# Two graph and expert layers: the adjacency filter moved, the second layer begun in units of two tiles, the last combination shared

### Which function is being tuned?

```python
def _L0_gnn_ref(x, adj, w):
    A = adj + jnp.eye(adj.shape[0])
    d_isqrt = jax.lax.rsqrt(jnp.sum(A, axis=1))
    h = jnp.matmul(A * d_isqrt[:, None] * d_isqrt[None, :], x)
    return jax.nn.elu(jnp.matmul(h, w))

# _L0_ffn_ref: 16 experts of width 256, each token goes to its best 2;
#   relu(x @ w1 + b1) @ w2 + b2, weighted by a softmax over the two, y = x + moe,
#   layer norm of y with gamma and beta
def _L1_gnn_ref(h, adj, simlar, W_proj, b_proj, W_gcn, b_gcn):
    filt = jnp.tanh(adj * simlar) * (adj > 0)          # simlar is adj
    ...                                                # the 350 largest of each row are kept
    h2 = jnp.tanh(h @ W_proj + b_proj)
    return jax.nn.relu(new_adj @ (h2 @ W_gcn) + b_gcn)

# _L1_ffn_ref: 16 experts, best 2; (silu(x @ w1) * (x @ w2)) @ w3, weighted

x = x + _L0_gnn_ref(_layernorm(x), adj, L0_gnn_w)
x = x + _L0_ffn_ref(_layernorm(x), ...)
x = x + _L1_gnn_ref(_layernorm(x), adj, adj, L1_gnn_W_proj, ...)
x = x + _L1_ffn_ref(_layernorm(x), ...)
```

### What does the change do?

- Filter: 12 early pieces of two tiles by 512 columns on ScalarE, spread by hand between its routing steps of layer 0 (three passes each: relu, square, tanh); 40 pieces of one tile by 512 columns in the slot loop; none behind it.
- Second layer: units of two tiles instead of groups of four. The residual itself is transposed and projected with weights from which the mean over their rows is taken out (`centre`), and the layer norm's scale is applied behind the projection, with the bias, on VectorE. The aggregation takes tanh's output; `gcn_w` is applied behind the aggregation, in `to_token_major`.
- `expert_out` is laid out by partition, so that a token load is contiguous in each partition; layer 0's load is 8 transfers instead of 4.
- TensorE's routing steps have other places among the products, in both layers; VectorE and ScalarE take their routing steps in another order.
- Last combination: groups 2 and 3 on TensorE, by matrices with the token weights on the diagonal (`mix`), which ScalarE builds in slots 12 to 19; groups 0 and 1 on VectorE as before.

```diff
-    FIRST_LEFT = 5
+    BY_PE = (2, 3)
+    MIX_FROM = 12
+    FIRST_LEFT = 2
-    EARLY_PIECES, LATE_PIECES = 6, 8
-    FILTER_FROM, FILTER_TO = DOWN, MAIN - 1
+    FILTER_FROM, FILTER_TO = 2, MAIN
     LOOP_PIECES = FILTER_TO - FILTER_FROM
+    EARLY_PIECES = (NT * NG - LOOP_PIECES) // 2
...
+                by_row = expert_out.rearrange("(p t k) d -> p t (k d)", p=P, k=K)
+                n = UT if l == 0 else GT
+                for g in range(NU) if l == 0 else (2, 0, 3, 1):
+                    sp.dma_start(tok[l][:, g * n:(g + 1) * n, :, :].rearrange("p t k d -> p t (k d)"),
+                                 by_row[:, g * n:(g + 1) * n, :]).then_inc(tok_in[l][g], 16)
...
+            def after_aggregation0():          # ScalarE
+                aggregated_out(0, 0)
+                elu_halves(0, 0)
+                aggregated_out(0, 1)
+                elu_halves(0, 1)
+                tokens_out(0, 0)
+                xnT_out(0, 0)
+                some_filter(2)
+                tokens_out(0, 1)
+                xnT_out(0, 1)
+                aggregated_out(0, 2)
+                elu_halves(0, 2)
+                some_filter(6)
+                tokens_out(0, 2)
+                xnT_out(0, 2)
+                some_filter(2)
+                aggregated_out(0, 3)
+                elu_halves(0, 3)
+                some_filter(4)
+                tokens_out(0, 3)
+                xnT_out(0, 3)
+                some_filter(4)
+                weights_exp(0)
+                some_filter(3 * EARLY_PIECES)
...
-            for k in range(PIECES - LATE_PIECES, PIECES):
-                filter_piece(k, piece(k))
...
+            for u in range(NU):                # ScalarE
+                act.wait_ge(x2_turned, u + 1)
+                nc.scalar.copy(wide[:, u % 2, 0:UW], bank[4 + u % 2][:, 0:UW]).then_inc(x2T_ready, 1)
+                act.wait_ge(proj_scaled, u + 1)
+                nc.scalar.activation(xagg[:, u * UT:(u + 1) * UT, :],
+                                     hbuf[:, u % 2, :].rearrange("p (t d) -> p t d", t=UT),
+                                     ACT.Tanh).then_inc(h2_ready, 1)
...
+                residual_group(l, 0)           # VectorE
+                residual_group(l, 1)
+                route_group(l, 0)
+                if l == 0:
+                    route_group(l, 1)
+                    residual_group(l, 2)
+                else:
+                    residual_group(l, 2)
+                    route_group(l, 1)
+                route_group(l, 2)
+                residual_group(l, 3)
+                route_group(l, 3)
...
+            for u in range(NU):                # VectorE
+                combine(0, u, u, UT, xagg)
+                unit_stats(xagg, u, mix_stats)
+                for t in range(u * UT, (u + 1) * UT):
                     steps.inc(V.scalar_tensor_tensor(out=xagg[:, t, :], in0=xagg[:, t, :], scalar=mv[:, t, 0:1],
                                                      in1=gamma[:], op0=ALU.subtract, op1=ALU.mult))
+                if u >= 1:
+                    scaled_projection(u - 1)
+                steps.wait()
+                dve.wait_ge(mix_scale, u + 1)
...
+                unit_stats(xres, u, x2_stats)
...
             graph_layer_end(0, [
-                (7, to_token_major, 0), (11, to_token_major, 1), (17, turn_tokens, 0), (19, gate_logits, 0),
-                (21, to_token_major, 2), (22, count_ranks, 0), (25, turn_tokens, 1), (26, gate_logits, 1),
-                (30, count_ranks, 1), (31, turn_tokens, 2), (32, gate_logits, 2), (34, count_ranks, 2)])
+                (5, to_token_major, 0), (9, to_token_major, 1), (15, turn_tokens, 0), (16, gate_logits, 0),
+                (19, count_ranks, 0), (20, turn_tokens, 1), (22, gate_logits, 1), (23, to_token_major, 2),
+                (25, count_ranks, 1), (34, turn_tokens, 2), (36, gate_logits, 2)])
...
+            for u in range(NU):                # TensorE
+                pe.wait_ge(x2_ready, u + 1)
...
+                for b in range(UT):
+                    last = T.transpose(bank[4 + u % 2][:, b * P:(b + 1) * P], xres[:, u * UT + b, :], ident[:])
+                last.then_inc(x2_turned, 1)
+                if u >= 1:
+                    unit_in(u - 1)
...
+                    some_products(BESIDE_TURN)      # 1
+                pe.wait_ge(x2T_ready, u + 1)
...
+                for b in range(UT):
+                    last = T.matmul(bank[6 + u % 2][:, b * P:(b + 1) * P], wide[:, u % 2, b * P:(b + 1) * P], proj_w[:],
+                                    start=True, stop=True)
+                last.then_inc(proj_done, 1)
+                if u >= 1:
+                    some_products(BESIDE_PROJ)      # 4
+            unit_in(NU - 1)
+
             graph_layer_end(1, [
-                (6, to_token_major, 0), (10, to_token_major, 1), (12, turn_tokens, 0), (13, gate_logits, 0),
-                (16, count_ranks, 0), (18, to_token_major, 2), (18, turn_tokens, 1), (19, gate_logits, 1)])
+                (3, to_token_major, 0), (5, to_token_major, 1), (10, turn_tokens, 0), (11, gate_logits, 0),
+                (14, count_ranks, 0), (14, to_token_major, 2), (15, turn_tokens, 1), (16, gate_logits, 1),
+                (18, count_ranks, 1), (21, turn_tokens, 2), (22, gate_logits, 2)])
             slots(1)
+            pe.wait_ge(mix_built, K * GT * len(BY_PE))
...
+            for n, g in enumerate(BY_PE):
+                pe.wait_ge(tok_in[1][g], 16)
                 for b in range(GT):
+                    for k in range(K):
+                        last = T.matmul(bank[n][:, b * P:(b + 1) * P], mix[:, g * GT + b, k, :],
+                                        tok[1][:, g * GT + b, k, :], start=False,
+                                        stop=(b == GT - 1 and k == K - 1))
+                last.then_inc(mixed, 1)
```

More of the change, by code:

```diff
@@ L57, in gnn_moe_gnn_moe_kernel @@
     GW = GT * P
+    UT = 2
+    NU = NT // UT
+    UW = UT * P
+    BESIDE_TURN, BESIDE_PROJ = 1, 4
     K = 2
@@ L638, in xnT_out, with early_pieces @@
                 nc.scalar.copy(xnT[g % 2], bank[6 + g % 2][:]).then_inc(xnT_ready[l], 1)
[L640 to L651, removed]
+            def early_pieces():
+                done = 0
+                for first in range(0, EARLY_PIECES, 2):
+                    both = (first, first + 1)
+                    for n, f in enumerate((ACT.Relu, ACT.Square, ACT.Tanh)):
+                        for k in both:
+                            if n == 0:
+                                act.wait_ge(agg_done[0], 2 * k // NT + 1)
+                            else:
+                                act.wait_ge(early_filter, done - 1)
+                            ins = nc.scalar.activation(piece(k), piece(k), f)
+                            if n < 2:
+                                ins.then_inc(early_filter, 1)
+                                done += 1
+                            else:
+                                ins.then_inc(filtered, 1)
+                                done += k == first
+                            yield
+                    done -= 1
@@ L656, in filter_piece, with after_aggregation1 @@
+            def after_aggregation1():
+                aggregated_out(1, 0)
+                aggregated_out(1, 1)
+                tokens_out(1, 0)
+                xnT_out(1, 0)
+                tokens_out(1, 1)
+                aggregated_out(1, 2)
+                xnT_out(1, 1)
+                tokens_out(1, 2)
+                xnT_out(1, 2)
+                aggregated_out(1, 3)
+                tokens_out(1, 3)
+                xnT_out(1, 3)
+                weights_exp(1)
             def filter_piece(k, a):
@@ new lines, in scaled_projection @@
+            def scaled_projection(u):
+                dve.wait_ge(proj_done, u + 1)
+                dve.wait_ge(x2_scale, u + 1)
+                if u >= 2:
+                    dve.wait_ge(h2_ready, u - 1)
+                for i in range(UT):
+                    last = V.scalar_tensor_tensor(out=hbuf[:, u % 2, i * D:(i + 1) * D],
+                                                  in0=bank[6 + u % 2][:, i * D:(i + 1) * D],
+                                                  scalar=rstd[:, u * UT + i:u * UT + i + 1], in1=proj_b[:],
+                                                  op0=ALU.mult, op1=ALU.add)
+                    if i < UT - 1:
+                        steps.inc(last)
+                last.then_inc(proj_scaled, 1)
@@ L1267, in graph_layer_end @@
                 else:
-                    for g in range(NG):
-                        tiles = range(NT - (2 * GT if g >= 2 else GT), NT)
-                        todo += [(lambda go=go, last=j == NT - 1: go().then_inc(agg_done[1], 1) if last else go())
-                                 for j, go in zip(tiles, products(g, tiles, 0, NT - 1))]
+                    todo = [product1(i, j) for i, j in sorted(todo1)]
                 def until(n):
@@ L1406, in _, with product1, go @@
```

(12 more changed lines are left out.)

258 lines of the change are left out of this document (123 added, 135 removed).

### Where does the old version spend its time?

One profiled execution on the slowest core, in us unless ns is written; L12 is line 12 of the kernel. 1 busy time (PEld: TensorE's weight loads), 2 busy tenths in 40 slices (PEclk: granted clock), 3 DMA queues, 4 the chain that ended last, 5 costly groups with the idle time before them and its releaser, 6 DMA issues. The chain is left out here.

```text
span 453.4 us, 6819 instructions
## 1 busy us (share of the span) xinstructions
PE 305.1 (67%) x1687; PEld 222.8 (49%) x1688; DVE 277.4 (61%) x1024; ACT 195.4 (43%) x408; POOL 176.8 (39%) x225
## 2 busy tenths in 40 slices
PE   4396999999430298879201799999830099999910
PEld 4385665554220297777200344454420089989900
DVE  3999995278648166877698940018778134444417
ACT  5678673345239556777561321314310124334400
POOL 2202211005777055676604420000777526666620
PEclk9989999999955578999755599999955579999975
DMA  8886633501115455665150092000363657777535
GB/s 290 339 352 257 254 119 110 169 1 33 51 54 132 95 143 154 181 190 154 29 186 0 1 291 81 0 0 1 85 195 113 169 156 237 249 253 228 190 107 181
DMA packets 50713, 66.06 MB, mean 146 GB/s; under 512 B 7333, under 2 KB 38466, under 8 KB 48497
## 3 DMA queue, kind: packets, MB, share of 16 engines
q1 hardware_dynamic: 39888, 46.12, 33.0%
q10 hardware_dynamic: 6048, 11.01, 6.8%
q0 software_dynamic: 4736, 8.47, 5.8%
HBM read 42.93 MB, written 12.94 MB: 123 GB/s over the span
## 5 line engine op out<-in xcount | busy, mean ns | idle before, releaser
L500 POOL DMA_INDIRECT expert_out<-slot_out,early x84 | 85.1, 1013 | 69.0 <-DVE early L1020 40.5
L486 POOL DMA_INDIRECT dispatched<-xmoe,pos x64 | 63.5, 992 | 100.6 <-DVE pos L897 82.3
L1176 PE MATMUL bank<-adjT,xagg 128*128 128x512 f32 x128 | 61.3, 596 | 0.0
L1165 PE MATMUL bank<-adjT,xagg 128*128 128x512 f32 x128 | 58.8, 603 | 0.0
L1326 PE MATMUL bank<-ident,slot_in 128*128 128x128 f32 x84 | 25.5, 304 | 46.9 <-DMA slot_in<-dispatched 46.5
L1197 PE MATMUL bank<-ident,region 128*128 128x128 f32 x256 | 37.1, 294 | 17.0 <-DMA region<-in_adj_dram 13.2
L1197 PEld LDWEIGHTS bank<-ident,region 128*128 128x128 f32 x256 | 32.9, 153 | 29.5 <-issue 21.3
L1317 PE MATMUL bank<-slotT,adjT 128*128 128x128 f32 x336 | 46.4, 283 | 0.8 <-issue 0.8
L1317 PEld LDWEIGHTS bank<-slotT,adjT 128*128 128x128 f32 x336 | 42.6, 199 | 1.3 <-issue 1.2
L1018 DVE COPY slotT<-bank 128x128 f32<-128x128 f32 x84 | 24.1, 286 | 30.0 <-PE bank L1326 28.6
L1136 DVE TENSOR_TENSOR hbuf<-adjT,bank 128x256 f32<-128x256 f32 x42 | 17.7, 422 | 35.7 <-ACT adjT L745 35.7
(11 more groups left out here) (162 smaller groups left out, 499.3 us busy)
## 6 DMA issues: line engine op xcount, KB each, us to landing
region<-in_adj_dram SPq DMA_DIRECT2D x16, 1024.0 KB, 5.5
adjT<-region ACTq DMA_DIRECT2D x42, 256.0 KB
slot_in<-dispatched SPq DMA_DIRECT2D x84, 65.0 KB, 2.3
region<-in_L_ffn_w_dram SPq DMA_DIRECT2D x42, 128.0 KB, 2.3
region<-in_L_ffn_w_dram SPq DMA_DIRECT2D x2, 2048.0 KB, 11.3
dispatched<-fill_rows SPq DMA_DIRECT2D x32, 65.0 KB, 3.6
region<-expert_out SPq DMA_DIRECT2D x4, 512.0 KB, 5.6
adjT<-expert_out SPq DMA_DIRECT2D x4, 512.0 KB, 5.6
```

What stands on the lines that cost most here:

```text
L486: G.indirect_dma_start(out=dispatched, out_offset=bass.IndirectOffsetOnAxis(ap=pos[:, k, t:t + 1], axis=0), in_=xmoe[:, t, :], in_offset=N ...
L500: G.indirect_dma_start(out=expert_out, out_offset=bass.IndirectOffsetOnAxis(ap=early[:, s:s + 1], axis=0), in_=slot_out[:, h, :], in_offse ...
L1165: return [lambda j=j: T.matmul(bank[g][:], xagg[:, j, :], adjT[:, j, g * GW:(g + 1) * GW], start=(j == first), stop=(j == last)) for j in ...
L1176: last = T.matmul(bank[g][:], xagg[:, j, :], adjT[:, j, g * GW:(g + 1) * GW], start=(j == 0), stop=(j == NT - 1))
```

### What were the times without the change?

| what | value |
|---|---|
| median of 3 runs | 454.66 us (454.21 to 458.32) |
| profiled execution's own time | 455.21 us |
| its span | 453.4 us |
| PE busy | 305.1 us (67%) |
| DVE busy | 277.4 us (61%) |
| ACT busy | 195.4 us (43%) |
| POOL busy | 176.8 us (39%) |
| HBM read, written | 42.93 MB, 12.94 MB |

### Did it help?

Change in run time: -2.8%.

The changed kernel took 443.84 us (median of 4 runs, 439.5 to 444.44); the kernel before took 455.23 us (median of 4 runs). The ratio is 0.972 (95%: 0.964 to 0.980): faster by 2.8%, 12 us slower than predicted and just above the range. Ratios and their intervals leave out the few executions that took over 1.5% longer than the fastest of their kernel; medians keep them. The profiled execution took 444.44 us, its span is 442.7 us.

A forecast was written before the change was run, and what follows sets the result against it. TensorE was taken to limit the second layer from first to last aggregation product, with GpSimd's sends behind. 454.7 - 20 (sends) - 4.5 (last combination) + 2 (slot loop) = 432 us, 8 times in 10 between 424 and 441.

The forecast's parts named there:

- the 4.3 that were counted for them: Second layer, late filter pieces gone: the combination starts at 231 us instead of 235.30, with the tokens' arrival.
- some 5 had been counted: TensorE before the last product: some 3 us of smaller transposes and projections added, plus 2 us of routing brought forward.
- 20 us less: End of layer 1's sends on GpSimd: about 339 us, set by group 3's routing and sends, 20 us less.
- the predicted 339: GpSimd's end in layer 1: last product near 311, about 17 us of group 3's routing, 10 us of sends.
- the prediction's 231 and 338: Predicted moments: second layer's combination starts near 231 us; layer 1's last send is issued at 338.
- The last combination: End of kernel: VectorE's 9.53 us halved, with TensorE's half beside it, 4.5 us less.
- A first product 8 us behind the combination: Second layer: a two-tile unit reaches a first product in about 8 us instead of 22, near 239.
- The wait for the tokens: Before the second layer's combination: without late filter pieces it starts with the tokens' arrival, near 231 us.
- The slot loop: Loop filter pieces of 512 instead of 416 columns cost about 2 us over 40 slots.
- Layer 0's re-placement: Layer 0's routing: nothing counted, because group 3, not group 0, will set the end of the sends.
- The strongest other side: 18 early ScalarE passes delay layer 0's routing (+21 us), longer loop pieces add 6: 457 us; slower by over 1%: 0.03.

### Why was the prediction wrong, point by point?

The changed kernel was predicted at 432 us and took 443.84, 2.8% less than before. The direction and the mechanism were right, the size was not. Predicted and profiled span differ by 12.0 us (430.7, which is the 432 less 1.3 us between the median and the span of the kernel before, and 442.7).

The main cause of the gain is that the second layer's products start earlier. VectorE's 8 late filter pieces, 12.34 us, are gone, and a unit of two tiles reaches a first product 9.6 us behind the start of the second layer's combination where a group of four took 21.8. So the first product starts at 242.42 us instead of 257.11, 14.7 us earlier. Leaving out the late pieces alone in the kernel before brought 3.8 us by the medians and 1.3% by the ratio, in keeping with the 4.3 that were counted for them; no run undoes the smaller units alone. About half of the 14.7 us then goes before the last product, which ends only 7.4 us earlier: the stretch between them grew from 67.7 to 75.0 us, of which some 5 had been counted. With the routing brought forward, GpSimd's last send of layer 1 is issued 12.6 us earlier. The shared last combination shortens the end by 2.2 to 2.5 us more; the whole time doesn't tell it from none.

- **The step that failed: "20 us less" at the end of layer 1's sends.** Measured were 12.6 (the sends end at 346.69 us instead of 359.24). The step counted 72 us from the first product to the last, as if TensorE never waited (the 67.7 us of before and some 5 of transposes, projections and routing steps), and 28 us from there to the end of the sends: 17 of group 3's routing, 10 of its sends, rounded up. Measured were 75.0 and 29.3: 4.3 of the 7.7 us by which the sends end later than the predicted 339 (1.8 come from the combination's later start, 1.6 from the first product). Two rank counts, pairs of small matmuls that find each token's place in its expert's run, stand in the wrong place. Group 1's comes before its data: TensorE waits 2.99 us, and six product records behind it take 4.49 us instead of 2.82, with a granted clock of 0.50, the lower of its two levels, for part of them. (With filler products earlier in the stage the same wait was followed by 2.79 us at 1.00, so the wait alone doesn't lower the clock.) Group 2's stands behind the last product and group 3's steps: VectorE waits 5.91 us for it and begins group 3 2 us late. With these two steps moved, and nothing else, the stretch from the combination's start to the last send went from 111.7 us to 106.8, and the routing behind the last product from 19.2 us to 17.2; the kernel took 438.17 us beside 442.45 of the changed one on the same chip, 4.3 us less, with intervals that don't meet. That 106.8 is so near the 107 which the prediction's 231 and 338 make is in part luck: the first product came 1.6 us later than counted, the products took 1.2 us less. The diff showed the places of the steps; the prediction added up their durations and didn't ask when each one's data would be ready.
- **Nothing was counted between the last send and the first slot load.** It took 6.0 us by issues instead of 3.4, and 5.6 and 5.0 in two more executions. Before it go 16 writes of filler rows on the same queue, and near it copies of the first slots' weights on ScalarE's queue. With the writes on two queues it took 5.8, with the copies held back 5.7, with both 4.0 and 4.3. So it may be that either alone is enough to hold the landing; with a spread of 1 us and one trace of each single edit that isn't shown. The time didn't fall measurably with both changed (0.957 of the kernel before with and without), so the worth of this step, and what the rest of the wait consists of, stays open.
- **The last combination: 4.5 us predicted, 2.2 to 2.5 measured in its stage.** Halving VectorE's 9.5 us doesn't halve the stage. TensorE's half takes 6.68 us, a copy and a store follow it, and the last loads only let VectorE's second part start at 436.56 us. With all four groups back on VectorE the end took 16.4 us from the last token load's issue instead of 13.8 to 14.2; the whole time, 0.972 of the kernel before against 0.967 to 0.972, doesn't tell the two apart.
- **A first product 8 us behind the combination: 9.6.** VectorE takes about 4.9 us for each unit, and the first product stands behind the second unit's transposes, for which TensorE waits 2.54 us on VectorE.
- **The wait for the tokens was over-counted:** 4.7 us from the load's issue to the combination, 3.3 measured; a gain of about 1.5.
- **The slot loop: +2 us predicted, no cost shown.** From layer 0's first return to the token loads' issue 64.3 us became 64.7 to 65.5 in three executions of the changed kernel; its variants with the same loop pieces show 62.8 to 66.9. The whole stretch from the adjacency's last transpose to the token loads' issue grew by 2.0 us in the first execution and by 0.7 and 1.3 in two others. That the first agrees with the +2 is luck: 1.2 us of it came between layer 0's last send and its first return, where nothing was counted and the two others show no growth.
- **Layer 0's re-placement: nothing predicted, nothing found.** With the old places of layer 0's routing steps put back, the kernel took 436.2 us against 436.69.
- **The strongest other side was wrong.** Early filter passes were to delay layer 0's routing by up to 21 us. With half of them, all those between the routing steps, left out, its sends took 47.68 us from first to last, with them 47.66, and they began as long behind the load stage.

The gap adds up: the adjacency's load stage ended 1.3 us later (73.50 against 72.18 us; 73.5 to 77.0 in all the executions of changed kernels), the wait for tokens gives -1.5, the first product 1.6, the products 3.0, routing and sends 1.3, the first slot load 2.6, the slots of layer 1 1.5 (76.9 us against 75.4; the same kernel showed 75.2 and 77.0 at other times), the last combination 2.3: 12.1 of the 12.0 us. The load stage, for which nothing was counted, can weigh more than this sum says: on one chip it ended at 72.65 us in the kernel before without its late pieces and at 75.99 in the changed kernel, one execution of each. Why it ended later was not settled: moving one widened bias load behind it made it 2 us earlier on one chip and not on another.

### What carries over to other kernels?

A stage bounded by one in-order engine takes its summed work only if every step placed into it finds its data ready: for each re-placed step, read when its input is finished and what stands behind it, since two misplaced steps of 0.2 us here cost 4.3 us. Halving the longest worker of a last stage gains only down to the next one, here the other engine's half with its copy and store. Before judging what an engine's clock is worth, count the windows from the stage's own start and see that the clock rose under the work that matters: of two fillers here one raised it only ahead of the products, the other under them, and there the products ended 2 to 3 us sooner.

### What did the runs show of the hardware?

- The first slot load waits for the sends and the fill writes. It came 3.1 to 3.4 us behind the last send's issue in the order of the kernel before and 4.0 to 6.7 us in the changed one and its variants, in one kernel behind 3.5 us in which the DMA engines were 5% busy. The Trainium skill, DMA: Bandwidth & Descriptors, "Anatomy of one DMA — SWDGE (gpsimd) path", gives about 2.0 us of fixed cost, mostly for the completion; the wait here was longer, and the runs don't show which of the awaited transfers landed last.
- GpSimd sends 128 rows every 1.26 us (0.96 busy, 0.30 of issue) in most sends of all kernels (48 of the 62 intervals in the changed one are 1.26 or 1.27 us); the large gaps were waits for VectorE's positions.
- In six traces a hole of 2.97 to 2.99 us in a row of products was followed by products partly at the lower granted clock (0.50): six records in 4.31 to 4.49 us, where they take 2.82 without the hole. In a seventh, with filler products ahead of the stage, the same hole of 2.99 us was followed by six records in 2.79 us at 1.00. The hole alone doesn't decide it.
